# An RWKV token mixer with a ternary feed-forward layer: own orders for the first and last two steps

## The chip, the cores and the metric

One core of a Trainium2 chip runs the kernel as one program. Its engines are TensorE (PE, with its weight loads as PEld), VectorE (DVE), ScalarE (ACT), GpSimd (POOL) and SyncE (SP), which issues the DMA transfers. Each engine works through its own queue in the order in which it was written; waits on semaphores tie the queues together. The metric is the device time of one execution in microseconds, and less is better.

## The reference

The input is 8 sequences of 2048 tokens with 256 channels. Each token is mixed with the one before it, with three sets of coefficients; three products with Wk, Wv and Wr follow. A recurrence over time (WKV, in its numerically safe form with a running maximum) runs along k and v. Its result is gated and multiplied by Wo. After a residual sum and a layer norm comes a feed-forward layer whose weights are rounded to -1, 0 and 1 times a scale, with a layer norm ahead of each product. A residual sum and a layer norm end it.

```python
k = k_in @ Wk; v = v_in @ Wv; r = sigmoid(r_in @ Wr)
rwkv = wkv(time_decay, time_first, k, v)       # a scan over the tokens
x = layernorm(x + (r * rwkv) @ Wo)
h = gelu(layer_norm(x, ln1_g, ln1_b) @ ternary(w1).T + b1)
x = layernorm(x + layer_norm(h, ln2_g, ln2_b) @ ternary(w2).T + b2)
```

## The kernel before

The tokens are cut into 32 tiles of 512 (`NT` = 32, four tiles a sequence). A tile passes through three stages, one step of the software pipeline each. In step i the engines work on three or four tiles at once: on the recurrence of tile i, on the Wo product, the layer norm and the `up` product of tile i-1, on the `down` product of tile i-2, and on the final norm of tile i-3. So there are 35 steps, the first two without older tiles, the last three without younger ones. Every engine's order is written out by hand in a function `step(i, j)` (PE L404, ACT L585, DVE L823, POOL L972, SP L239) with conditions `here(i - 2)` and the like; `tail_step` (PE L385, ACT L558) holds the order when no new tile comes.

On PE a step is `att(i-1)` (Wo product, 16 f32 passes, L295), `kvr(i, 1)` (second half of the k, v, r products, L274), `down(i-2)` (four quarters of 128 tokens, each 8 x 3 matmuls, L345 to L349), `square_rows` (L305) and `sums` (L314), which add up u squared for the second norm, `turn_h(i-1)` (8 transposes, L284), `kvr(i+1, 0)` and `up(i-1)` (8 blocks of 4 matmuls into three banks of PSUM, L327 and L329). `kvr(i+1, 0)` may write the r bank only when ACT's `copy_sums` (L492) has read the sums from it.

On DVE the recurrence is `wkv_a` (a scan for the running maximum, L654, and dlt, L657), `density` (a pair of scans, L663), `steps_of_v`, `gate_arg`, `gaps` (a pair of scans, L682) and `wkv_c`, whose last instruction writes rwkv (L698). Between them stand `mix` (L715), `residual` (L733), `row_stats`, `low_h` (L721), `low_u` (L727), `stream` (L752, writes the residual stream) and `z_part` and `z_stats` of the final norm. ACT does the exponentials and gelus, `high_h`, `high_u` (L525, a bf16 copy u_hi of u), `squares` (L532), the copies out of PSUM and the final scaling `z_end` (L537). `low_u` subtracts u_hi from u; `down` uses u_hi twice and u_lo once as PE's weights. POOL makes differences of tokens (`diffs`, L913) and the small statistics: `rs_ln1`, `norm_h` (writes hn, L934), `rs_ln2` (L945 to L958), `rs_ln3`.

The feed-forward weights are prepared in the first two steps: `weight_abs` on ACT, `weight_sums` on PE, `weight_means`, `ternary_w1` and `norm_cols` on DVE in step 0, ahead of `density(0)`; `ternary_w2` in step 0 behind `gate_arg(0)`; `bias_cols`, `mean_rows` and `const_rows` on PE and `centre_w2`, `row_constants`, `w2_low` on DVE in step 1. PE's first instruction waits for all three matrices Wk, Wv and Wr (L441). The last tile's output is one transfer like all others (L253).

Of the kernel before, what the change touches and what calls it, by code (L numbers as in the profile page):

```python
# [49 lines left out]
NH = 4  # L50


def build(nc, x_in, x_by_channel, Wk, Wv, Wr, Wo, time_decay, time_first, mix_k, mix_v, mix_r,
# [13 lines left out]
    with ExitStack() as ctx:  # L67
# [101 lines left out]
        up_ready = sem("up_ready"); u_done = sem("u_done"); usq_done = sem("usq_done"); hi_done = sem("hi_done"); lo_done = sem("lo_done")  # L169
# [11 lines left out]
        w2_raw, w2_pos = flat_usq[:, 0:FC * H], flat_usq[:, FC * H:2 * FC * H]  # L181
        w2_tern = x1c[:, 1:3].rearrange("p j q h -> p (j q) h")
# [25 lines left out]
        def _(sp):  # L208
# [13 lines left out]
            for n, w in enumerate((Wk, Wv, Wr)):  # L222
                sp.dma_start(wkvr[:, n], w.rearrange("(c p) n -> p c n", p=P)).then_inc(ld_wkvr, 16)
# [15 lines left out]
            def step(i, j, b):  # L239
# [10 lines left out]
                if here(i - 3):  # L250
# [6 lines left out]
            sp.wait_ge(st_out, 16 * NT)  # L257

        @block.tensor
        def _(pe):  # L260
            def kvr(i, h):
                n = KC * i + h
                to_k, to_v, to_r = (0, dlt_done, k_ready), (1, v_done, v_ready), (2, tr_done, r_ready)
                for w, used, ready in (to_k, to_v, to_r):
                    if h == 0:
# [43 lines left out]
            def sums(i):  # L309
# [711 lines left out]
```

## Time and profile before

| what | us |
|---|---|
| median of 3 runs | 1221.22 (1220.55 to 1223.31) |
| the profiled execution | 1221.55 |
| its span, first to last instruction | 1219.8 |
| PE busy in the span | 1152.0 |
| DVE / ACT / POOL busy | 1068.3 / 986.8 / 443.8 |

Times in the rows below count from the start of the span. "L" and a number is a line of the kernel before. A step is read from the start of one `att` to the start of the next. An engine's idle time stands in brackets at the instruction that ended it, with what that instruction had waited for.

### The profile page before, as it was taken

The numbers are of one execution on the slowest core, as the hardware profiler recorded it, in microseconds if no ns is written. First come the engines' busy times: TensorE is split into PE (matmuls) and PEld (weight loads), VectorE is DVE, ScalarE is ACT, GpSimd is POOL, SyncE is SP. The second block draws the span as 40 slices with busy tenths as digits, with TensorE's granted clock in tenths as the row PEclk, the third lists the DMA queues.
The fourth block names the chain that finished last, engine by engine and source line by source line (L and its number), as shares of the span: only waits on it lengthen the run. The fifth ranks groups of instructions, "written<-read, shape, count | busy, mean of one in ns | idle before, by whom it ended". The sixth has DMA issues, their size and how long they took to land.

```text
span 1219.8 us, 18417 instructions
## 1 busy us (share of the span) xinstructions
PE 1152.0 (94%) x6466; PEld 717.1 (59%) x6466; DVE 1068.3 (88%) x1693; ACT 986.8 (81%) x1304; POOL 443.8 (36%) x684
## 2 busy tenths in 40 slices
PE   5499999999999999999999999999999999999874
PEld 2356566655656665565666566666656666665553
DVE  6898999999999999999989999998999999999642
ACT  4587888898888889888888888888888888898853
POOL 2102443323444433344443334434333443423222
PEclk9699999999999999999999999999999999999888
DMA  8010101111110111111011111111111111100000
GB/s 280 1 35 18 36 19 52 53 52 53 49 39 18 53 52 53 53 40 44 22 53 53 52 52 36 41 29 53 53 52 53 35 34 36 35 19 18 18 18 35
DMA packets 47084, 54.83 MB, mean 45 GB/s; under 512 B 3600, under 2 KB 38544, under 8 KB 46992
## 3 DMA queue, kind: packets, MB, share of 16 engines
q1 hardware_dynamic: 46992, 53.66, 14.5%
q8 instruction: 51, 0.84, 0.3%
q14 instruction: 41, 0.34, 0.1%
HBM read 36.88 MB, written 16.78 MB: 44 GB/s over the span
## 4 chain that ended last, share of the span: by engine, by line
PE 86%; DVE 3%; issue 2%; ACT 2%; POOL 1%; ACTq 0%; POOLq 0%; DVEq 0%
PE kvr_ps L274 25%; PE row_ps L345 9%; PE row_ps L349 9%; PE row_ps L347 9%; PE up_ps L327 9%; PE up_ps L329 9%; PE row_ps L295 8%; PE kvr_ps L305 4%; PE kvr_ps L314 2%; PE up_ps L284 2%; ACT L610 0%; DVE e L682 0%; DVE u_lo L727 0%; ACT u_hi L525 0%; ACT proj L518 0%
## 5 line engine op out<-in xcount | busy, mean ns | idle before, releaser
L274 PE MATMUL kvr_ps<-mixed,wkvr 128*128 128x512 f32 x768 | 350.8, 600 | 17.3 <-DMA wkvr<-in_L_attn_Wr 10.4
L345 PE MATMUL row_ps<-w_hi,u_hi 128*128 128x257 f16 x1024 | 282.5, 276 | 6.8 <-DVE u_lo L727 6.2
L349 PE MATMUL row_ps<-w_hi,u_lo 128*128 128x257 f16 x1024 | 280.0, 273 | 0.0
L347 PE MATMUL row_ps<-w_lo,u_hi 128*128 128x256 f16 x1024 | 278.1, 272 | 0.0
L274 PEld LDWEIGHTS kvr_ps<-mixed,wkvr 128*128 128x128 f32 x768 | 141.7, 191 | 182.5 <-issue 163.3
L913 POOL TENSOR_TENSOR diff<-xT 128x1024 f32<-128x1024 f32 x32 | 60.6, 1895 | 445.5 <-DVE u_lo L727 425.8
L327 PE MATMUL up_ps<-hT_hi,w_tern 128*128 128x512 bf16 x512 | 195.6, 382 | 4.9 <-DVE hT_lo L721 4.8
L329 PE MATMUL up_ps<-hT_lo,w_tern 128*128 128x512 f16 x512 | 195.5, 382 | 0.0
L499 ACT ACTIVATE u<-up_ps,b1f 128x512 f32<-128x512 f32 x256 | 168.4, 687 | 26.0 <-PE up_ps L329 20.1
L727 DVE TENSOR_TENSOR u_lo<-u,u_hi 128x2048 f16<-128x2048 f32 x64 | 145.4, 2272 | 18.5 <-ACT u_hi L525 18.5
L663 DVE TENSOR_TENSOR_SCAN hist<-e,hist 128x512 f32<-128x512 f32 x64 | 87.4, 1404 | 59.2 <-ACT e L469 59.2
L295 PE MATMUL row_ps<-wo,rwkv 128*128 128x256 f32 x512 | 118.2, 385 | 18.2 <-DVE rwkv L698 18.2
L715 DVE SCALAR_TENSOR_TENSOR mixed<-diff,tcol,xT 128x512 f32<-128x512 f32 x192 | 132.3, 744 | 0.1
L525 ACT ACTIVATE u_hi<-u 128x2048 bf16<-128x2048 f32 x64 | 121.9, 1905 | 2.9
L295 PEld LDWEIGHTS row_ps<-wo,rwkv 128*128 128x128 f32 x512 | 98.8, 193 | 35.8 <-issue 19.0
L532 ACT ACTIVATE usq<-u 128x2048 f32<-128x2048 f32 x64 | 118.2, 1893 | 0.0
L345 PEld LDWEIGHTS row_ps<-w_hi,u_hi 128*128 128x128 bf16 x1024 | 99.6, 97 | 28.9 <-issue 10.1
L347 PEld LDWEIGHTS row_ps<-w_lo,u_hi 128*128 128x128 bf16 x1024 | 101.4, 99 | 22.6 <-issue 9.9
L349 PEld LDWEIGHTS row_ps<-w_hi,u_lo 128*128 128x128 f16 x1024 | 98.7, 96 | 15.3
L480 ACT ACTIVATE hist<-hist 128x1024 f32<-128x1024 f32 x32 | 33.9, 1060 | 84.0 <-DVE hist L663 84.0
L327 PEld LDWEIGHTS up_ps<-hT_hi,w_tern 128*128 128x128 bf16 x512 | 50.4, 99 | 71.1 <-DVE hT_lo L721 13.3
L654 DVE TENSOR_TENSOR_SCAN hist<-td,hist,kvr_ps 128x512 f32<-128x512 f32 x64 | 81.8, 1277 | 9.2 <-PE kvr_ps L274 5.7
(113 smaller groups left out, 1917.9 us busy)
## 6 DMA issues: line engine op xcount, KB each, us to landing
x_tok<-in_hidden SPq DMA_DIRECT2D x32, 512.0 KB, 3.9
out<-z_tok SPq DMA_DIRECT2D x32, 512.0 KB, 3.2
xT<-in_hidden_by_channel SPq DMA_DIRECT2D x48, 256.5 KB, 4.5
xT<-in_hidden_by_channel SPq DMA_DIRECT2D x16, 256.0 KB, 4.3
u<-in_L_ffn_w SPq DMA_DIRECT2D x1, 1024.0 KB, 8.1
usq<-in_L_ffn_w SPq DMA_DIRECT2D x1, 1024.0 KB, 10.6
wkvr<-in_L_attn_Wk SPq DMA_DIRECT2D x1, 256.0 KB, 2.9
wkvr<-in_L_attn_Wv SPq DMA_DIRECT2D x1, 256.0 KB, 3.1
```

The lines of the kernel that those rows point to most:

```text
L274: m = pe.matmul(kvr_ps[:, w, :], wkvr[:, w, c, h * P:(h + 1) * P], mixed[:, w, c, :], start=(c == 0), stop=(c == KC - 1))
L295: m = pe.matmul(row_ps[:, g, q * H:(q + 1) * H], rwkv[:, c, t], wo[:, c, :], start=(c == 0), stop=(c == KC - 1))
L327: pe.matmul(up_ps[:, f % UP, :], w1_tern[:, c, f * P:(f + 1) * P], hT_hi[:, c, :], start=(c == 0), stop=False)
L329: m = pe.matmul(up_ps[:, f % UP, :], w1_tern[:, c, f * P:(f + 1) * P], hT_lo[:, c, :], start=False, stop=(c == KC - 1))
L345: pe.matmul(row_ps[:, q % 2, 0:H + 1], u_hi[:, f, t], w2_hi[:, f, :], start=(f == 0), stop=False)
L347: pe.matmul(row_ps[:, q % 2, 0:H], u_hi[:, f, t], w2_lo[:, f, :], start=False, stop=False)
L349: m = pe.matmul(row_ps[:, q % 2, 0:H + 1], u_lo[:, f, t], w2_hi[:, f, :], start=False, stop=(f == FC - 1))
L499: act.activation(u[:, f, :], up_ps[:, f % UP, :], ACT.Gelu, bias=b1f[:, f:f + 1]).then_inc(u_done, 1)
L525: act.activation(u_hi[:, f, :], u[:, f, :], ACT.Copy).then_inc(hi_done, 1)
L532: act.activation(usq[:, f, :], u[:, f, :], ACT.Square).then_inc(usq_done, 1)
L715: v.scalar_tensor_tensor(out=mixed[:, w, c, :], in0=diff[:, c, :], scalar=tcol[:, 2 + w, c:c + 1], in1=xT[:, j, c, 0:TOK], op0=ALU.mult, o ...
L727: v.tensor_tensor(u_lo[:, f, :], u[:, f, :], u_hi[:, f, :], ALU.subtract).then_inc(lo_done, 1)
```

## The change

- **First two steps.** Each engine has a `first_step` and a `second_step` of its own. Most of the preparation of w2 moves into the first: `scaled(w2_raw)` ahead of `density(0)`, `rounded` behind `gate_arg(0)`, `const_rows` and `mean_rows` on PE ahead of `att(0)`, with their results in a bank of up_ps; the preparation of w1 moves into the second. On SP five small loads of columns move ahead of w1 and w2. PE waits for Wk, Wv and Wr one by one, and first runs 24 products of `ones` (`warm_up`). On DVE `mix(0)` stands ahead of the decay columns; on POOL `diffs(2)` waits for rwkv(0).
- **Last two steps.** `last_step` and `after_last` on PE, `after_last` on ACT and DVE: three quarters of `down` ahead of `turn_h`, `stream(30)` ahead of `density(31)`, `low_h(30)` ahead of `gate_arg(31)`, both halves of `low_u` ahead of `residual(31)`.
- **The last tile's output** goes out in four transfers, each when ACT has scaled its quarter; `rs_ln2` and `z_part` of that tile run for quarters 0 to 2 and then for quarter 3.
- **u_hi** is no array of its own: it is the upper 16 bits of each f32 of u, read where they lie. `high_u` is gone. gelus of a tile wait until `down` of the tile before is through.
- **In every step** `sums` is four transposes of 128 x 128 in place of four products with a column of ones, `copy_sums` copies 16 values a partition and stands ahead of `gammas`, and `rs_ln2` has nine instructions in place of seven.

```diff
+        u_hi = u[:].rearrange("p c t -> p (c t)").bitcast(BF16).rearrange("p (c t s) -> p c t s", c=FC, s=2)[:, :, :, 1]
...
             for n, w in enumerate((Wk, Wv, Wr)):
-                sp.dma_start(wkvr[:, n], w.rearrange("(c p) n -> p c n", p=P)).then_inc(ld_wkvr, 16)
+                sp.dma_start(wkvr[:, n], w.rearrange("(c p) n -> p c n", p=P)).then_inc(ld_wkvr[n], 16)
+            for n, vec in enumerate((ln1_g, ln1_b)):
+                sp.dma_start(lncol[:, n, :], vec).then_inc(ld_cols, 16)
+            for n, vec in enumerate((b1, ln2_g, ln2_b)):
+                sp.dma_start(fcol[:, n, :], vec).then_inc(ld_cols, 16)
...
-            sp.wait_ge(st_out, 16 * NT)
+            for q in range(Q):
+                sp.wait_ge(fin_done, NT + q)
+                settled(sp)
+                sp.dma_start(out_rows[NT - 1, :, q], z_tok[:, q]).then_inc(st_out, 16)
+            sp.wait_ge(st_out, 16 * (NT - 1 + Q))
...
                 for q in range(Q):
-                    m = pe.matmul(kvr_ps[:, SUM_BANK, q:q + 1], sqrow[:, q * P:(q + 1) * P], ones[:, 0:1],
-                                  start=True, stop=True)
+                    m = pe.transpose(kvr_ps[:, SUM_BANK, q * P:(q + 1) * P], sqrow[:, q * P:(q + 1) * P], ident[:])
...
+            def warm_up():
+                pe.wait_ge(s_ones, 1)
+                for n in range(WARM):
+                    pe.matmul(row_ps[:, 1, 0:P], ones[:], ones[:], start=True, stop=True)
+
+            def first_step():
+                kvr(0, 1)
+                weight_sums()
+                kvr(1, 0)
+                const_rows()
+                mean_rows()
+
+            def second_step():
+                pe.wait_ge(wo_done, 1)
+                pe.wait_ge(w_mean, 1)
+                att(0)
+                kvr(1, 1)
+                bias_cols()
+                pe.wait_ge(s_ident, 1)
+                turn_h(0)
+                up(0, 0, 3)
+                kvr(2, 0)
+                up(0, 3, FC)
...
+            def last_step(i):
+                att(i - 1)
+                kvr(i, 1)
+                down(i - 2, 0, 3)
+                turn_h(i - 1)
+                down(i - 2, 3, Q)
+                square_rows(i - 2)
+                up(i - 1, 0, 6)
+                sums(i - 2)
+                up(i - 1, 6, FC)
+
+            def after_last(i):
+                att(i - 1)
+                down(i - 2, 0, 3)
+                turn_h(i - 1)
+                down(i - 2, 3, Q)
+                square_rows(i - 2)
+                up(i - 1, 0, 6)
+                sums(i - 2)
+                up(i - 1, 6, FC)
+                down(i - 1, 0, 2)
+                square_rows(i - 1)
+                down(i - 1, 2, 3)
+                sums(i - 1)
+                down(i - 1, 3, Q)
...
             def gelus(i, f0, f1):
                 if later(i):
-                    act.wait_ge(lo_done, 2 * i)
+                    act.wait_ge(down_ready, Q * i)
...
+                persists(i)
+                if here(i + 1):
+                    copy_sums(i - 2)
+                gammas(i)
+                if here(i + 1):
+                    high_h(i - 1)
...
+            def after_last(i):
+                squares(i - 2, 0)
+                squares(i - 2, 1)
+                copy_down(i - 2, 0)
+                copy_down(i - 2, 1)
+                high_h(i - 1)
+                copy_down(i - 2, 2)
+                copy_down(i - 2, 3)
+                z_end(i - 3)
+                gelus(i - 1, 0, 3)
+                copy_rows(i - 2)
+                gelus(i - 1, 3, 6)
+                copy_sums(i - 2)
+                gelus(i - 1, 6, FC)
+                squares(i - 1, 0)
+                squares(i - 1, 1)
+                copy_down(i - 1, 0)
+                copy_down(i - 1, 1)
+                copy_rows(i - 1)
+                copy_down(i - 1, 2)
+                copy_sums(i - 1)
+                z_end(i - 2)
+                copy_down(i - 1, 3)
+                z_end(i - 1)
...
             def low_u(i, part):
                 f = slice(part * FC // 2, (part + 1) * FC // 2)
-                v.wait_ge(hi_done, 2 * i + part + 1)
+                v.wait_ge(u_done, FC * i + FC // 2 * (part + 1))
+                if later(i):
+                    v.wait_ge(down_ready, Q * i)
                 v.tensor_tensor(u_lo[:, f, :], u[:, f, :], u_hi[:, f, :], ALU.subtract).then_inc(lo_done, 1)
...
+            def first_step():
+                wkv_a(0, 1)
+                mix(1, 1, 0, 3)
+                weight_means()
+                norm_cols()
+                scaled(w2_raw, 1, w2_cut)
+                density(0)
+                steps_of_v(0, 0)
+                gate_arg(0)
+                rounded(w2_tern.rearrange("p c h -> p (c h)"), w2_raw, w2_cut, w2_tern_done)
+                gaps(0)
+                wkv_c(0, 0)
+                wkv_a(1, 0)
+                centre_w2()
+                row_constants()
+
+            def second_step():
+                residual(0, 0, 0)
+                residual(0, 0, 1)
+                row_stats(0, 0)
+                wkv_a(1, 1)
+                ternary_w1()
+                mix(2, 2, 0, 1)
+                density(1)
+                low_h(0)
+                bias_consts()
...
+            def after_last(i, j):
+                low_u(i - 2, 0)
+                low_u(i - 2, 1)
+                residual(i - 1, (j - 1) % JT, 0)
+                residual(i - 1, (j - 1) % JT, 1)
+                row_stats(i - 1, (j - 1) % JT)
+                z_part(i - 3, (j - 3) % JT, 0, Q)
+                z_stats(i - 3)
+                low_h(i - 1)
+                stream(i - 1, (j - 1) % JT)
+                low_u(i - 1, 0)
+                low_u(i - 1, 1)
+                z_part(i - 2, (j - 2) % JT, 0, Q)
+                z_stats(i - 2)
+                z_part(i - 1, (j - 1) % JT, 0, 3)
+                z_part(i - 1, (j - 1) % JT, 3, Q)
+                z_stats(i - 1)
...
             v.wait_ge(ld_w, 16 * 5)
+            mix(0, 0, 0, 3)
...
                 if here(i + 1):
+                    if at(i, 1):
+                        g.wait_ge(rwkv_done, 1)
...
-                if here(i - 2):
-                    rs_ln2(i - 2)
+                if at(i, NT + 1):
+                    rs_ln2(NT - 1, 0, 3)
+                    rs_ln2(NT - 1, 3, Q)
+                elif here(i - 2):
+                    rs_ln2(i - 2, 0, Q)
```

## Rows read from the trace of the kernel before

**Rows 1.** The page, part 1: busy us (share of the span) x instructions.

```profile
PE 1152.0 (94%) x6466; PEld 717.1 (59%) x6466; DVE 1068.3 (88%) x1693; ACT 986.8 (81%) x1304; POOL 443.8 (36%) x684
```

**Rows 2.** Stretches: us, busy us (x instructions) by engine, clock, DMA share, GB/s.

```profile
80.00:1117.60 1037.60, 1028.32 (x5802) 639.62 (x5801) 952.79 (x1506) 879.72 (x1157) 401.60 (x605) 1.00 0.14 42
1117.60:1154.40 36.80, 32.45 (x190) 20.50 (x189) 27.64 (x48) 29.41 (x40) 11.84 (x20) 0.91 0.04 15
1154.40:1204.90 50.50, 41.25 (x297) 29.22 (x295) 21.76 (x44) 28.77 (x40) 12.95 (x24) 0.93 0.06 22
1204.90:1219.80 14.90, 0.01 (x1) 0.00 (x0) 3.37 (x12) 2.46 (x5) 3.88 (x11) 0.61 0.10 36
```

**Rows 3.** Waits, 300 to 1100 us: who <- for whom: us, times, longest.

```profile
DVE hist L663 <- ACT e L469: 42.2, 23, 1.8
...
DVE x_tok L733 <- PE row_ps L295: 5.7, 23, 0.6
```

**Rows 4.** Timeline of PE over one middle step: start, us, instruction, [idle before].

```profile
1010.53 3.62 PE L295 MATMUL row_ps<-wo,rwkv 128*128 128x256 f32 x16
...
1019.14 0.27 PE L345 MATMUL row_ps<-w_hi,u_hi 128*128 128x257 f16 x1
...
1029.83 1.92 PE L305 MATMUL kvr_ps<-usq,ones 128*32 128x512 f32 x16
1031.68 1.09 PE L284 MATMUL up_ps<-ident,hn 128*128 128x128 f32 x8
1032.69 1.05 PE L314 MATMUL kvr_ps<-ones,sqrow 128*128 128x1 f32 x8
1033.60 3.68 PE L274 MATMUL kvr_ps<-mixed,wkvr 128*128 128x512 f32 x8
1037.51 1.95 PE L274 MATMUL kvr_ps<-mixed,wkvr 128*128 128x512 f32 x4 [0.23 <-issue]
...
1046.21 1.03 PE L295 MATMUL row_ps<-wo,rwkv 128*128 128x256 f32 x4
```

**Rows 5.** Timeline: scan pairs on DVE in steps 2 and 29, POOL and ACT beside.

```profile
98.14 2.46 DVE L663 TENSOR_TENSOR_SCAN hist<-e,hist 128x512 f32<-128x512 f32 x2 [5.20 <-ACT e L469]
...
1026.31 2.77 DVE L663 TENSOR_TENSOR_SCAN hist<-e,hist 128x512 f32<-128x512 f32 x2 [1.84 <-ACT e L469]
1026.91 0.97 POOL L965 TENSOR_SCALAR rs<-mv 128x4 f32<-128x4 f32 x1
...
1035.37 2.45 DVE L682 TENSOR_TENSOR_SCAN e<-hist,gap_end,e 128x512 f32<-128x512 f32 x2
...
1037.25 0.17 ACT L492 ACTIVATE sq_tok<-kvr_ps 128x4 f32<-128x4 f32 x1
```

**Rows 6.** Timeline of the first two steps.

```profile
10.45 12.02 PE L274 MATMUL kvr_ps<-mixed,wkvr 128*128 128x512 f32 x24 [10.45 <-DMA wkvr<-in_L_attn_Wr]
18.06 1.90 POOL L913 TENSOR_TENSOR diff<-xT 128x1024 f32<-128x1024 f32 x1 [11.37 <-DMA xT<-in_hidden_by_channel]
46.14 6.06 PE L295 MATMUL row_ps<-wo,rwkv 128*128 128x256 f32 x16 [18.21 <-DVE rwkv L698]
...
81.78 1.67 DVE L752 SCALAR_TENSOR_TENSOR x1c<-x_tok,rs,const_row 128x256 f32<-128x256 f32 x4
```

**Rows 7.** Timeline of the last steps.

```profile
1144.96 0.61 PE L327 MATMUL up_ps<-hT_hi,w_tern 128*128 128x512 bf16 x1 [4.35 <-DVE hT_lo L721]
...
1168.88 1.97 PE L284 MATMUL up_ps<-ident,hn 128*128 128x128 f32 x8 [4.15 <-POOL hn L934]
...
1188.40 1.91 ACT L525 ACTIVATE u_hi<-u 128x2048 bf16<-128x2048 f32 x1
...
1192.69 0.28 PE L345 MATMUL row_ps<-w_hi,u_hi 128*128 128x257 f16 x1 [2.23 <-DVE u_lo L727]
...
1205.61 0.20 POOL L945 TENSOR_SCALAR rs<-proj 128x4 f32<-128x4 f32 x1 [7.13 <-ACT proj L518]
...
1216.45 0.37 SPq L253 DMA_DIRECT2D out<-z_tok  x1
```

More of the change, by code:

```diff
@@ L50 @@
 NH = 4
+WARM = 24
 def build(nc, x_in, x_by_channel, Wk, Wv, Wr, Wo, time_decay, time_first, mix_k, mix_v, mix_r,
@@ L445, in _ @@
+            first_step()
+            second_step()
+            for i in range(2, NT - 1):
+                step(i)
+            last_step(NT - 1)
+            after_last(NT)
         @block.scalar
@@ new lines, in weight_scales, with w2_high @@
+                act.activation(wo[:], wo[:], ACT.Copy, scale=0.25).then_inc(wo_done, 1)
+            def w2_high():
+                act.wait_ge(w2_centred, 1)
+                act.activation(w2_hi[:, :, 0:H], w2_full, ACT.Copy).then_inc(w2_hi_done, 1)
+            def first_step():
+                values(0, 0, 1)
+                clamps(0, 1)
+                gates(0, 0, 1)
+                act.preload_act_table_set("natural_log_exp_and_others")
+                weights(0)
+                bias_blocks()
+                ln_den(0)
+                act.preload_act_table_set("gelu_and_others")
+                persists(0)
+                gammas(0)
+                weight_scales()
+                values(1, 1, 0)
+                gates(1, 1, 0)
@@ new lines, in second_step @@
+            def second_step():
+                w2_high()
+                clamps(1, 0)
+                values(1, 1, 1)
+                clamps(1, 1)
+                gates(1, 1, 1)
+                act.preload_act_table_set("natural_log_exp_and_others")
+                weights(1)
+                act.wait_ge(ln_cols, 1)
+                high_h(0)
+                ln_den(1)
+                act.preload_act_table_set("gelu_and_others")
+                act.wait_ge(b1_done, 1)
+                gelus(0, 0, 2)
+                persists(1)
+                gammas(1)
+                gelus(0, 2, 3)
+                values(2, 2, 0)
+                gates(2, 2, 0)
+                gelus(0, 3, FC)
@@ L643, in _ @@
             gates(0, 0, 0)
+            clamps(0, 0)
             weight_abs()
-            steps(step, act)
+            first_step()
+            second_step()
+            for i in range(2, NT):
+                step(i, i % JT)
+            after_last(NT)
         @block.vector
@@ new lines, in second_step @@
+            def second_step():
+                residual(0, 0, 0)
[7 more added lines that the diff above has]
+                bias_consts()
+                steps_of_v(1, 1)
+                gate_arg(1)
+                mix(2, 2, 1, 3)
+                gaps(1)
+                wkv_c(1, 1)
+                wkv_a(2, 0)
+                w2_low()
+                v.wait_ge(const_done, 1)
+                stream(0, 0)
@@ L889, in _ @@
             v.wait_ge(carried, 1)
-            mix(0, 0, 0, 3)
             wkv_a(0, 0)
-            steps(step, v)
+            first_step()
+            second_step()
+            for i in range(2, NT):
+                step(i, i % JT)
+            after_last(NT, NT % JT)
         @block.gpsimd
```

345 lines of the change are left out of this document (114 added, 231 removed).

## The prediction

> **What bounds the kernel now.** I read the page's first line, then the stretches of the span, then the waits and the order of one middle step. TensorE (PE) is busy 94% of the span, but that is a mean [rows 1]. By stretches, PE fills 1028.3 of 1037.6 us from 80.0 to 1117.6, and in the last 102.2 us it lacks 28.5 us, 14.9 of them in one piece behind its last matmul [rows 2]. At the start it waits 10.45 us for a load and 18.21 us for rwkv ahead of the first Wo product [rows 6]. So three stages have three limits. At both ends the limit is a chain that crosses the engines. In the middle a step takes 46.21 - 10.53 = 35.68 us [rows 4] and two rings are almost equally long: PE's own work, and a ring of VectorE (DVE) with ScalarE (ACT) in it. DVE's waits there are 42.2/23 = 1.83 us a step for ACT's exp, which belong to its own ring (dlt, clamps, exp, density), and only 5.7/23 = 0.25 us a step for PE [rows 3]. So if PE alone became faster, a step could fall to 35.43 us and no further.
>
> **Middle steps.** Four edits touch them.
> (a) `sums` as 4 transposes. Today 8 passes take 33.60 - 32.69 = 0.91 us; 8 transposes of the same width take 32.69 - 31.68 = 1.01 us [rows 4], so 4 take 0.5: PE gains 0.41.
> (b) `copy_sums` ahead of `gammas`. Today PE's r product waits 0.23 us for it [rows 4]; it will be done about 2 us sooner and the wait goes. PE's ring is then 35.68 - 0.41 - 0.23 = 35.04, below DVE's 35.43.
> (c) `high_u` goes: 2 x 1.91 us of ACT a step [rows 7]. ACT has idle time in the middle (880 of 1037.6 us busy) and `low_u` does not wait for it there, so it is worth nothing in the middle.
> (d) u_hi is read in place, a 16-bit value every 4 bytes, as PE's weights and by `low_u`. No row shows such a load. 96 `down` matmuls start over 29.83 - 19.14 = 10.69 us, 0.111 each, with contiguous 16-bit weights. The nearest row with a 4-byte pitch is the 4-byte weights of `sums`: one column a pass, so nothing but loads, at 0.91/8 = 0.114 each [rows 4]. If that is the price, 64 loads a step add 64 x 0.003 = 0.2 us, inside the 0.39 us by which PE's ring is now the shorter. I take nothing; the upper end, a load that nothing hides, is rival 3. `low_u` already has an f32 operand; I take its time as unchanged.
> What takes the place of (b)? `copy_sums` releases nine small GpSimd (POOL) instructions, `rs_ln2` (it grows by two). Today they start behind the `gaps` scans: that pair starts at 1035.37, `copy_sums` only at 1037.25 [rows 5]. Moved, they start with the scans. A scan pair with two SBUF inputs that has POOL's small instructions beside it is on record: `density` takes 2.77 us in a middle step against 2.46 alone, and POOL's instruction 0.97 [rows 5]. The 0.31 us lies in DVE's ring: 35.43 + 0.31 = 35.74. So the 0.25 is eaten and I forecast a middle step unchanged: 0 us over 28 steps, from -7 (no collision) to +5 (0.2 a step).
> The Trainium skill, page "SBUF — State Buffer", section "Who interferes with whom", says that GpSimd and VectorE share a port pair as an exclusive lock, taken for a whole instruction, also when VectorE has two SBUF inputs against GpSimd's reads. By that rule each scan waits for at most one POOL instruction, which is rival 2 below; by the `density` row the middle is unchanged.
>
> **Head.** What counts is when DVE leaves step 1, at `stream(0)`'s end, 81.78 + 1.67 = 83.45 [rows 6], because step 2 then waits for DVE.
> Start: PE waits until 10.45 for Wr, the last of three matrices, then runs four passes at half clock. Afterwards it waits for Wk alone, and 24 f32 `ones` products keep it busy from about 1 us. They are 48 passes of 128 columns; a 512-column pass takes 0.43 at full clock and 0.86 at half, so a quarter is 0.11 or 0.215 and they end between 7 and 11.4; I take 8.4. With `mix(0)` first on DVE, k(0) is there about 3 us sooner. But `mix(1)` needs POOL's diff, which waits for xT(1) until 18.06 [rows 6], and five small loads of 0.43 to 0.47 us issue each now stand on SP's queue ahead of w1, w2 and xT(1): 0 to 2.4 us later. `mix(1)` (4.06) thus ends at 24.0 to 26.4 against 25.1. The early gain is spent there.
> Next DVE drops ternary_w1 (5.3 us) before `density(0)` for one pass over w2 (1.28): `density(0)` 2.5 to 4.9 sooner, rwkv(0) 3.7 to 6.1 sooner (40.0 to 42.4, was 46.1). PE then has const_rows and mean_rows ahead of `att(0)`. const_rows follows an idle PE, so at half clock it takes what `att(0)` takes now, about 5.9 [rows 6], from w2's rounding at 33.9 to 36.2; mean_rows 3.7. `att(0)` starts at 43.5 to 45.8, runs at full clock (3.6) and ends 2.6 to 4.8 us sooner. Step 1 gains no more: ternary_w1 (3.7 to 5.3) comes in, centre_w2 and row_constants (2.8) go out. `stream(0)` ends 1 to 4 us sooner; I take -2.5. The two new PE waits in first_step hold `att(0)` behind mean_rows, which is where half the gain goes.
>
> **Tail**, in the old trace's time, with step 31's `att(30)` at 1117.58.
> 1. PE sits 4.35 us before `up(30)` [rows 7], since `low_h(30)` stands behind `gaps`. New: down(29) starts at 1126.2; three quarters at 2.67 end at 1134.2, transposes 1135.3, last quarter 1138.0, squares 1139.9. high_h ends at 1136.2, low_h at 1138.5: `up` starts at 1139.9, at full clock. `stream(30)` fills DVE's 1.83 us wait for exp. But ACT's gelus stand behind persists and gammas (1144.1), and only three banks of up_ps exist, so `up` ends at 1149.6. `att(31)` starts there: 4.8 us sooner than 1154.37.
> 2. DVE does low_u(30) 1149.4 to 1154.0, residuals 1155.2, row_stats 1157.2; today 1163.1. Three quarters of down(30) run meanwhile, 1154.7 to 1162.8. POOL's answer (5.8 us today) comes at 1163.0, so the transposes start there against 1168.88 [rows 7]; last quarter 1166.8, squares 1168.7, `up(31)` with sums to 1176.1 against 1187.4: 11.3 sooner.
> 3. Today PE's first down quarter of tile 31 waits until 1192.69, for high_u (1.91) and low_u (2.29) behind the last gelu [rows 7]. New: last gelu 1177.0, low_u 1179.3. PE ends at 1191.2 against 1204.9.
> 4. Behind PE 14.9 us stand now: POOL's chain from 1205.61, DVE, POOL, ACT, and 1219.8 - 1216.45 = 3.35 us for the store [rows 7]. New: `rs_ln2` has two instructions more (2.94 + 0.56 = 3.5) and runs twice on POOL, first from 1189.1; the fourth part ends at 1196.2. Then z 0.45, stats and aggregation 2.0, rs_ln3 1.8, z_end 2.1, store about 2.5: end at 1205.3. The fourth part's `rs_ln2` queues behind the first's, which costs about 1 us; output in parts hides only some of the store.
> Tail: 1219.8 - 1205.3 = 14.5 sooner; -11 if the hand-overs between engines that I left out add up, -16 if the idle-clock pieces also vanish.
>
> **Sum.** -2.5 + 0 - 14.5 = -17.0 us. The profiled execution took 1221.55 (span 1219.8 plus 1.75), the median of the runs is 1221.22; from the median 1204.2.
>
> **Rivals.**
> 1. The middle gains too: `rs_ln2` does not slow the `gaps` scans, 28 x 0.25 = 7 us more: 1197. For it: today's `gaps` pairs beside POOL's first two instructions take 2.45. Against: these start in the pair's last 0.2 us.
> 2. The middle loses: each of the two `gaps` scans waits for a whole POOL instruction of 0.20 us [rows 7], 35.43 + 0.40 = 35.83, so 0.15 x 28 = 4 us: 1208. For it: the nine start together with the scans, in every step. Against: beside more POOL work the `density` pair loses only 0.31.
> 3. Slower: weight loads at a 4-byte pitch are not hidden. It decides from PE's spare 0.39 us a step: 0.39/64 = 6 ns a load. Each further ns costs 64 x 28 = 1.8 us, so from about 16 ns on the gain of 17 is gone. Fully bare, a load costs 0.114: 64 x 0.114 = 7.3 us on 35.04, a step of 42.3 and a time of about 1204 + 32 x 6.9 = 1425. For it: no contiguous row bounds it. Against: 4-byte weights show 0.114 as a whole pass, hidden under `att`'s passes.
> 4. The new tail order does not do what it says: hn(31) still comes late because POOL or DVE hold each other up, so steps 2 and 3 keep only the 4.8 and the high_u part: about 1213.
>
> **How the numbers follow.** Forecast 0.55, rival 1 0.15, rival 2 0.12, rival 4 0.10, rival 3 0.08. Bounds: -5 -7 -16 gives 1193, -0.5 +5 -11 gives 1214.7. The range 1194 to 1214 leaves out rival 3 and about a tenth of the rest. Within 0.2% (2.4 us, about what a measurement of this kernel can tell from no change) lies only a small part of rival 4 and of rival 3: 0.03. Slower 0.08, faster 0.89.
>
> **What would show it.** Right: middle steps of 35.4 to 35.8 us with `gaps` pairs near 2.75 and PE idle 0.3 to 0.7 us a step; no wait for `copy_sums`; `att(1)` some 4 us sooner, `stream(0)`'s end 1 to 4; `up(30)` without the 4.35; PE's end about 14 us nearer to the start of step 31. Wrong: `down` starts more than 0.117 apart (rival 3), steps of 35.0 (PE, not DVE, was the ring), `mix(1)` not waiting for xT(1), or turn_h(31) still idle before hn.

## The result, and the profile after

The kernel after takes **1193.62 us** (1193.17 to 1194.32) against 1221.47 for the kernel before on the same chip: ratio 0.977, 95% interval 0.976 to 0.979. The forecast was 1204.2, with a range of 1194 to 1214. The sign was right; the gain is 27.9 us where 17.0 were forecast, and the time lies just outside the range, on its fast side. The profiled execution has a span of 1191.5 us, 28.3 less than before.

The page's line on the engines (answers [rows 1]; busy us, share of the span, instructions):

```profile
PE 1137.2 (95%) x6354; PEld 705.5 (59%) x6386; DVE 1063.6 (89%) x1693; ACT 882.1 (74%) x1240; POOL 517.5 (43%) x757
```

The stretches (answers [rows 2]; us, then busy us of PE, weight loads, DVE, ACT, POOL, then PE's clock, DMA share, GB/s). The borders are the starts of `att(0)`, `att(1)`, of step 31 (`att(30)`), of `att(31)`, and about PE's end:

```profile
0.00:42.20 42.20, 32.63 (x118) 22.01 (x119) 30.11 (x44) 25.51 (x41) 6.72 (x15) 0.92 0.64 203
42.20:76.70 34.50, 26.19 (x112) 13.88 (x112) 29.84 (x40) 21.07 (x26) 9.76 (x9) 0.80 0.00 1
76.70:1105.60 1028.90, 1011.21 (x5657) 623.37 (x5685) 951.04 (x1507) 784.68 (x1099) 464.45 (x663) 1.00 0.15 43
1105.60:1137.00 31.40, 29.38 (x185) 19.35 (x185) 27.64 (x49) 23.92 (x32) 10.58 (x15) 1.00 0.00 1
1137.00:1178.00 41.00, 37.43 (x287) 26.85 (x287) 21.47 (x44) 24.48 (x39) 20.92 (x40) 1.00 0.08 27
1178.00:1191.50 13.50, 0.34 (x4) 0.05 (x1) 3.46 (x12) 2.46 (x5) 5.04 (x16) 0.71 0.23 78
```

Where the 28.3 us went is read from the starts of `att` (PE's first instruction of a step) in the two timelines:

| stretch | before | after | difference | forecast |
|---|---|---|---|---|
| head: start to `att(2)` | 117.74 | 114.65 | -3.1 | -2.5 |
| 28 middle steps: `att(2)` to `att(30)` | 999.84 | 990.91 | -8.9 | 0 |
| tail: `att(30)` to the end | 102.22 | 85.94 | -16.3 | -14.5 |

So head and tail came within 2.4 us of their forecasts and a gain of 8.9 us in the middle was missed. A middle step is 35.34 us (before 35.68). What PE, DVE and POOL do in one such step (start, us, instruction, [idle before <- releaser]; answers [rows 4] and [rows 5]):

```profile
1013.65 2.18 POOL L1011 TENSOR_SCALAR hn<-x_tok,rs 128x256 f32<-128x256 f32 x4 [0.24 <-POOL rs L1003]
1015.31 2.77 DVE L705 TENSOR_TENSOR_SCAN hist<-e,hist 128x512 f32<-128x512 f32 x2 [1.84 <-ACT e L487]
1015.92 0.97 POOL L1046 TENSOR_SCALAR rs<-mv 128x4 f32<-128x4 f32 x1
1021.69 0.66 PE L319 MATMUL kvr_ps<-ident,sqrow 128*128 128x128 f32 x4
1022.18 5.32 PE L279 MATMUL kvr_ps<-mixed,wkvr 128*128 128x512 f32 x12
1023.89 0.17 ACT L511 ACTIVATE sq_tok<-kvr_ps 128x16 f32<-128x16 f32 x1
1024.24 0.27 POOL L1022 TENSOR_SCALAR rs<-proj 128x4 f32<-128x4 f32 x1 [3.52 <-ACT sq_tok L511]
1024.37 2.45 DVE L724 TENSOR_TENSOR_SCAN e<-hist,gap_end,e 128x512 f32<-128x512 f32 x2
1024.47 1.17 POOL L1023 TENSOR_TENSOR sq_pair<-sq_tok 128x8 f32<-128x8 f32 x1
1025.71 1.10 POOL L1025 TENSOR_TENSOR rs<-sq_pair 128x4 f32<-128x4 f32 x1
1026.77 0.19 POOL L1026 TENSOR_TENSOR rs<-rs 128x4 f32<-128x4 f32 x1
1027.96 0.38 PE L334 MATMUL up_ps<-hT_lo,w_tern 128*128 128x512 f16 x1 [0.46 <-DVE hT_lo L763]
```

Three things stand there. The k, v and r passes run unbroken, the wait of [rows 4] is gone. POOL's `rs_ln2` (L1022 on) starts with the `gaps` scans (L724), exactly the collision that the prediction foresaw; but the pair still takes 2.45, and POOL pays: instructions that take 0.20 alone (as L1026 does, at the pair's end) take 1.17 and 1.10. And PE now waits 0.46 for `low_h`: it follows DVE.

The waits, 300 to 1100 us (answers [rows 3]; who <- for whom, us, times, longest):

```profile
DVE hist L705 <- ACT e L487: 42.3, 23, 1.8
...
PE up_ps L334 <- DVE hT_lo L763: 10.6, 23, 0.5
```

DVE's wait for PE's `att` (0.25 us a step in [rows 3]) has no line any more; what is left on DVE is its own ring through exp.

Head and tail (answers [rows 6] and [rows 7]):

```profile
1.08 8.00 PE L392 MATMUL row_ps<-ones 128*128 128x128 f32 x48 [1.08 <-POOL ones L976]
8.93 2.31 PE L279 MATMUL kvr_ps<-mixed,wkvr 128*128 128x512 f32 x5
18.30 1.89 POOL L990 TENSOR_TENSOR diff<-xT 128x1024 f32<-128x1024 f32 x1 [11.66 <-DMA xT<-in_hidden_by_channel]
33.64 5.28 PE L374 MATMUL up_ps<-x1c 128*128 128x256 f32 x16 [6.53 <-DVE x1c L827]
79.03 1.67 DVE L796 SCALAR_TENSOR_TENSOR x1c<-x_tok,rs,const_row 128x256 f32<-128x256 f32 x4
...
1132.21 0.39 PE L332 MATMUL up_ps<-hT_hi,w_tern 128*128 128x512 bf16 x1 [1.86 <-ACT u L518]
1142.05 0.28 PE L350 MATMUL row_ps<-w_hi,u 128*128 128x257 f16 x1 [1.46 <-DVE x_tok L777]
1150.34 1.09 PE L289 MATMUL up_ps<-ident,hn 128*128 128x128 f32 x8 [0.17 <-POOL hn L1011]
1166.49 0.28 PE L350 MATMUL row_ps<-w_hi,u 128*128 128x257 f16 x1 [1.78 <-DVE u_lo L771]
1176.09 0.19 POOL L1022 TENSOR_SCALAR rs<-proj 128x3 f32<-128x3 f32 x1 [2.27 <-ACT sq_tok L511]
1182.79 0.48 DVE L806 SCALAR_TENSOR_TENSOR z_tok<-proj,rs,x1c 128x256 f32<-128x256 f32 x1 [0.64 <-POOL rs L1039]
```

`att(0)` starts at 42.21 instead of 46.14, `stream(0)` at 79.03 instead of 81.78. In the tail the wait of 4.35 us in [rows 7] for `low_h(30)` is gone and that of 4.15 for `norm_h` is 0.17; what comes up in their place is small (1.86 for a gelu, 1.46 for a residual, 1.78 for `low_u`).

### The profile page after: what moved, and what is told of

It is laid out like the page before. It is cut to its first block and busy times, and to the rows that moved or that the text cites. A ratio compares the mean times of both kernels' runs of the same rounds, so it can differ in the third digit from the quotient of the medians.

```text
span 1191.5 us, 18253 instructions
## 1 busy us (share of the span) xinstructions
PE 1137.2 (95%) x6354; PEld 705.5 (59%) x6386; DVE 1063.6 (89%) x1693; ACT 882.1 (74%) x1240; POOL 517.5 (43%) x757
## 5 line engine op out<-in xcount | busy, mean ns | idle before, releaser
L279 PE MATMUL kvr_ps<-mixed,wkvr 128*128 128x512 f32 x768 | 340.3, 593 | 1.0 <-DVE mixed L757 1.0
L350 PE MATMUL row_ps<-w_hi,u 128*128 128x257 f16 x1024 | 281.8, 275 | 5.3 <-DVE u_lo L771 3.3
L352 PE MATMUL row_ps<-w_lo,u 128*128 128x256 f16 x1024 | 277.5, 271 | 0.0
L334 PE MATMUL up_ps<-hT_lo,w_tern 128*128 128x512 f16 x512 | 195.6, 382 | 14.8 <-DVE hT_lo L763 14.5
L518 ACT ACTIVATE u<-up_ps,b1f 128x512 f32<-128x512 f32 x256 | 174.9, 687 | 36.2 <-PE up_ps L334 35.7
L332 PE MATMUL up_ps<-hT_hi,w_tern 128*128 128x512 bf16 x480 | 183.6, 382 | 3.4 <-ACT u L518 1.9
L771 DVE TENSOR_TENSOR u_lo<-u 128x2048 f16<-128x2048 f32 x64 | 145.4, 2273 | 7.2 <-ACT u L518 7.0
L300 PE MATMUL row_ps<-wo,rwkv 128*128 128x256 f32 x512 | 115.7, 379 | 0.0
L350 PEld LDWEIGHTS row_ps<-w_hi,u 128*128 128x128 bf16 x1024 | 99.5, 97 | 26.7 <-issue 8.0
L352 PEld LDWEIGHTS row_ps<-w_lo,u 128*128 128x128 bf16 x1024 | 101.1, 99 | 22.1 <-issue 9.9
L469 ACT ACTIVATE vh<-kvr_ps 128x512 f32<-128x512 f32 x64 | 37.8, 591 | 79.8 <-PE kvr_ps L279 79.8
```

The costliest lines, as they stand in the source:

```text
L279: m = pe.matmul(kvr_ps[:, w, :], wkvr[:, w, c, h * P:(h + 1) * P], mixed[:, w, c, :], start=(c == 0), stop=(c == KC - 1))
L300: m = pe.matmul(row_ps[:, g, q * H:(q + 1) * H], rwkv[:, c, t], wo[:, c, :], start=(c == 0), stop=(c == KC - 1))
L332: pe.matmul(up_ps[:, f % UP, :], w1_tern[:, c, f * P:(f + 1) * P], hT_hi[:, c, :], start=(c == 0), stop=False)
L334: m = pe.matmul(up_ps[:, f % UP, :], w1_tern[:, c, f * P:(f + 1) * P], hT_lo[:, c, :], start=False, stop=(c == KC - 1))
L350: pe.matmul(row_ps[:, q % 2, 0:H + 1], u_hi[:, f, t], w2_hi[:, f, :], start=(f == 0), stop=False)
L352: pe.matmul(row_ps[:, q % 2, 0:H], u_hi[:, f, t], w2_lo[:, f, :], start=False, stop=False)
```

## The experiments

Two questions: what did the middle gain come from, and why did the foreseen collision not eat it? Times are medians, to be held against 1193.62 for the kernel after (e12, which starts from the kernel before, against that one). The runs come from four chips, on which the kernel before takes 1222.28 (e1 to e4), 1222.00 (e5 to e8), 1222.46 (e9 to e11) and 1222.75 us (e12), against 1221.47 in the measurement above. So a difference of about 1 us between two times shows little by itself; the step, the usual length of a middle step in the profile, tells more.

| run | edit | us | middle step |
|---|---|---|---|
| e1 | after, norm_h's factor first | 1184.04 | 35.04 |
| e2 | after, rs_ln3 behind density | 1194.12 | 35.34 |
| e3 | both | 1183.87 | 35.04 |
| e4 | after, both edits to the squares undone | 1204.38 | 35.70 |
| e9 | after, only the transposes undone | 1195.53 | 35.34 |
| e10 | after, only the early copy undone | 1203.29 | 35.68 |
| e12 | before, early copy alone | 1211.22 | 35.34 |
| e5 | e1, exp wait filled | 1171.49 | 34.66 |
| e11 | after, high_u back | 1201.19 | 35.36 |
| e7 | after, old order in step 31 | 1197.58 | 35.34 |
| e8 | after, one store at the end | 1195.54 | 35.35 |
| e6 | after, no warm-up | 1194.62 | 35.34 |

### Who costs density its 0.31 us (e1 to e3)

The prediction read 2.77 - 2.46 = 0.31 off [rows 5] and laid it on POOL's small instructions that run beside the `density` pair. In the rows above another instruction stands beside its start: the four `norm_h` pieces (L1011) end at 1015.83, half a microsecond into the pair.

**e1**, POOL computes what `norm_h` needs first (in short form; `stream` then waits for `rs1_done`):

```diff
-    rs1[0] = ...; rs1[1] = ...; rs1[4] = ...
-    rs1[2:4] = pow(rs1[0:2], nhalf)            -> rs1_done
+    rs1[1] = ...; rs1[4] = ...
+    rs1[3] = pow(rs1[1], nhalf)
     rs1[5] = rs1[4] * rs1[3]                   -> shift1_done
     norm_h
+    rs1[0] = ...; rs1[2] = pow(rs1[0], nhalf)  -> rs1_done
```

> In every step GpSimd computes only the factor that norm_h needs ahead of norm_h (two small instructions, a pow of four columns instead of eight); the factor for stream comes behind norm_h. norm_h's last piece should then end about 1 us earlier (a small instruction 0.3 and half of the pow, 1.76 - 1.01 = 0.75), ahead of the density pair instead of 0.5 us into it. Theory A (the first density scan waits for a norm_h piece that is already running): the density pair falls from 2.77 to 2.46 us, VectorE's ring from 35.34 to 35.03 us, PE's ring of 35.04 takes over, so a middle step is 35.05 to 35.10 and the time 1193.6 - 28 x 0.27 = 1186. Theory B (the small rs_ln3 instructions beside the scans cost the 0.31, as the prediction put it): they are still there, and more of them; the pair stays at 2.77 or grows, a step stays at 35.34 and the time at 1193.6.

**e2**, `rs_ln3` later (in steps that have a `density`):

```diff
+    g.wait_ge(den_done, KC * (i + 1))
     rs_ln3(i - 3)
```

> GpSimd's rs_ln3 waits until the density pair is over; norm_h stays where it is. Theory A (a running norm_h piece holds the first scan): nothing changes, pair 2.77 us, step 35.34, time 1193.6. Theory B (the small rs_ln3 instructions slow the scans): the pair falls to 2.46, a step to 35.05 and the time to 1186.

**e3**, both edits:

> norm_h ends earlier and rs_ln3 waits for the end of the density pair. Theory A: as with norm_h earlier alone, pair 2.46 us, step 35.05 to 35.10, time 1186. Theory B: as with rs_ln3 late alone, the same 1186. If both mechanisms hold in part, only this kernel reaches 2.46 and is the faster of the three.

Timeline of POOL and DVE in e1, then in e2:

```profile
583.72 2.18 POOL L1016 TENSOR_SCALAR hn<-x_tok,rs 128x256 f32<-128x256 f32 x4 [0.24 <-POOL rs L1002]
586.26 1.01 POOL L1008 TENSOR_TENSOR rs<-rs,nhalf 128x4 f32<-128x4 f32 x1
586.40 2.46 DVE L705 TENSOR_TENSOR_SCAN hist<-e,hist 128x512 f32<-128x512 f32 x2 [1.84 <-ACT e L487]
587.76 1.10 POOL L1052 TENSOR_SCALAR rs<-mv 128x4 f32<-128x4 f32 x1
```

```profile
589.86 2.17 POOL L1011 TENSOR_SCALAR hn<-x_tok,rs 128x256 f32<-128x256 f32 x4 [0.24 <-POOL rs L1003]
591.52 2.76 DVE L705 TENSOR_TENSOR_SCAN hist<-e,hist 128x512 f32<-128x512 f32 x2 [1.84 <-ACT e L487]
594.50 1.09 POOL L1046 TENSOR_SCALAR rs<-mv 128x4 f32<-128x4 f32 x1 [2.46 <-DVE hist L705]
```

Theory A holds, theory B falls. In e1 `norm_h` ends at 585.90, ahead of the pair: 2.46, in each of the middle steps, although small POOL instructions run beside it, one of them (L1052) stretched to 1.10. In e2 nothing of `rs_ln3` is left beside the pair and it still takes 2.76. e3 adds nothing to e1. The middle of e1 is 982.52 us against 990.91, 8.4 of its 9.6 us; the rest lies in head and tail.

So it is the instruction that starts second that pays. A scan that starts while a `norm_h` piece of 0.56 us is running is late by 0.31; a POOL instruction that comes while the scan runs is stretched, from 0.20 to 1.10. The Trainium skill, page "SBUF — State Buffer", section "Who interferes with whom", states this as an exclusive lock for whoever issues first, held for the whole instruction; on who pays, this case's traces agree, with 0.31 us on DVE in one order and about 0.9 us on POOL in the other.

On how much, the traces differ from it as far as the ends in a profile go, and what is measured decides. The scan of the kernel after has 0.52 us of the piece ahead of it and loses 0.31; in e5, further down, it has 0.44 and loses 0.23. In all 334 pairs, of twelve traces, that start with 0.3 to 0.55 us of a piece still to run, the loss is 0.21 us less than that rest, to within 0.01. And not every running instruction holds a scan: in e1 POOL's `pow` of four columns (L1008) starts 0.15 us ahead of the scan and runs 0.87 us into it, and that first scan takes 1.28 us, as it does with nothing beside it; so it is in 29 other steps of e1. In the kernel after, the first instruction of `rs_ln2` likewise has 0.14 us to run when the `gaps` pair starts, and the pair takes 2.45. What makes the difference, the 256 columns of a piece against four or the kind of instruction, no run here separates.

### What the step of 35.68 us was made of (e4, e9, e10, e12)

**e4** takes back both edits to the squares, **e9** the transposes (`copy_sums` reads four sums again), **e10** the place of `copy_sums`; **e12** makes the move of `copy_sums` alone, in the kernel before.

```diff
# e9, in e4 too
-    m = pe.transpose(kvr_ps[:, SUM_BANK, q*P:(q+1)*P], sqrow[:, q*P:(q+1)*P], ident[:])
+    m = pe.matmul(kvr_ps[:, SUM_BANK, q:q+1], sqrow[:, q*P:(q+1)*P], ones[:, 0:1], ...)
# e10, in e4 too; e12 is the same move the other way, in before
     persists(i)
-    copy_sums(i - 2)
     gammas(i)
     high_h(i - 1)
+    copy_sums(i - 2)
```

> The kernel after with its two edits to the squares undone: sums again as four f32 products with a column of ones, copy_sums again behind gammas and high_h; all else (no high_u, u's high part in place, head, tail) stays. If these two edits carry the whole gain of the middle: PE's ring is 35.04 + 0.41 + 0.23 = 35.68 again, a middle step 35.68 and the time 1193.6 + 28 x 0.34 = 1203.1. If the gain came from ACT's lost high_u or from u's high part in place instead: step 35.34, time 1193.6.

> Of the two edits to the squares only the early copy_sums: sums is again four f32 products. Theory P (the prediction's: PE's own ring set the step of 35.68, made of 0.41 for sums and 0.23 for the wait; DVE's ring of 35.34 is next): PE's ring is 35.04 + 0.41 = 35.45, time 1193.6 + 28 x 0.11 = 1196.7. Theory M (a ring through all engines set it: gate_arg on VectorE, persists, gammas, high_h and copy_sums on ACT, the r passes, up and att on PE, residual to density on VectorE; the length of sums is not in it): the early copy alone breaks it, and PE's own work, 34.66 where PE never waits, plus 0.43 is still below 35.34: step 35.34, time 1193.6.

> Of the two edits to the squares only the four transposes: copy_sums stands behind gammas and high_h again. Theory P: PE's ring is 35.04 + 0.23 = 35.27, below VectorE's 35.34: step 35.34, time 1193.6. Theory M: PE comes to its r passes 0.4 us sooner and waits 0.4 us longer for copy_sums, the ring through all engines is as long as before: step 35.68 to 35.70, time 1203 to 1204.

> The kernel before with one edit: copy_sums between persists and gammas instead of behind gammas and high_h; sums (four products), high_u, head and tail as before. Theory M (the ring through all engines set the 35.68): the step is VectorE's own ring, 35.34 to 35.37, and the time 1222.2 - 28 x 0.33 = 1213. Theory P (PE's own ring): 35.68 less the wait of 0.23, 35.45, and the time 1216.

Theory M holds in all four. Undoing both gives 35.70 (e4). Undoing the transposes alone leaves the step at 35.34 (e9), undoing the place alone brings the whole 35.68 back (e10), and in the kernel before the moved line alone gives 35.34, its middle 990.63 us (e12; 1211.22 against 1222.75 on its chip). The rows of e10, ACT and PE:

```profile
1032.77 1.32 ACT L530 ACTIVATE dlt<-dlt,gbias 128x512 f32<-128x512 f32 x2
1033.99 1.24 ACT L494 ACTIVATE hT_hi<-up_ps,g1w 128x512 bf16<-128x512 f32 x2
1035.13 0.17 ACT L511 ACTIVATE sq_tok<-kvr_ps 128x16 f32<-128x16 f32 x1
1035.40 1.95 PE L279 MATMUL kvr_ps<-mixed,wkvr 128*128 128x512 f32 x4 [0.75 <-issue]
```

DVE's wait for `att` in e10, 300 to 1100 us, and then PE's second k, v and r passes in e12:

```profile
DVE x_tok L776 <- PE row_ps L300: 5.0, 21, 0.3
```

```profile
1027.13 5.40 PE L274 MATMUL kvr_ps<-mixed,wkvr 128*128 128x512 f32 x12
```

PE's r passes wait for `copy_sums`, that stands behind `gammas` and `high_h` on ACT, these behind `gate_arg` on DVE, and DVE waits for `att`, which comes behind the r passes: 5.0 us in 21 steps of e10, and not in e12 or in the kernel after, where the passes run unbroken. Where `sums` is 0.4 us shorter, PE just waits longer: 0.75 instead of the 0.23 of [rows 4]. So the transposes are worth nothing in the middle here and the move of one line is worth all of it. (Behind e5, where PE's own work sets the step, they could count; no run here shows that.)

The median of e9 is 1.9 us above that of the kernel after, its values reach from 1193.53 to 1196.4, and the profiled execution has a span of 1191.7. Step 31 is 0.4 us longer there (31.78 against 31.41), and on its chip the kernel before is 1.0 us slower too; where the rest comes from, the profile does not show.

### What comes next in the middle (e5)

The edit on DVE, on top of that of e1:

```diff
     z_stats(i - 3)
+    mix(i + 1, (j + 1) % JT, 0, 1)
     density(i)
     steps_of_v(i, j)
-    mix(i + 1, (j + 1) % JT, 0, 1)
     gate_arg(i)
```

> The kernel with norm_h earlier, and besides VectorE makes the first two mix products of the next tile (1.41 us) ahead of density, in its wait for ACT's exp (42.3/22 = 1.92 us a step), instead of behind it. Theory A (the middle is VectorE's ring by now and PE has about 0.4 us a step to spare: 0.35 us ahead of up's second product and small gaps): VectorE's ring loses 1.41 us, gets back about 0.7 as a wait for persists, PE's ring of about 34.65 sets the step, 28 x 0.39 = 11 us less: 1173. Rival (a VectorE product with two inputs in SBUF and a norm_h piece hold each other up): norm_h, which lies beside these products then, ends 0.5 to 1.4 us later and reaches into density again; step 35.3 or more, 1190 or more.

The window and the waits of e5, 300 to 1080 us, and one step:

```profile
300.00:1080.00 780.00, 779.72 (x4415) 484.40 (x4414) 740.97 (x1170) 605.81 (x859) 426.56 (x545) 1.00 0.15 44
```

```profile
DVE e L724 <- issue: 14.5, 23, 0.6
DVE hist L705 <- ACT e L487: 8.0, 22, 0.4
```

```profile
577.17 3.13 POOL L1017 TENSOR_SCALAR hn<-x_tok,rs 128x256 f32<-128x256 f32 x4 [0.24 <-POOL rs L1003]
577.93 1.56 DVE L757 SCALAR_TENSOR_TENSOR mixed<-diff,tcol,xT 128x512 f32<-128x512 f32 x2
579.85 2.69 DVE L705 TENSOR_TENSOR_SCAN hist<-e,hist 128x512 f32<-128x512 f32 x2 [0.36 <-ACT e L487]
```

A step is 34.66 us, the time 1171.49: 0.959 of before (0.958 to 0.960), the best of all the kernels here. PE is busy 779.72 of 780 us, so 34.66 is PE's own work in this order, and filling waits gains no more. The rival's collision takes place too (`norm_h` 3.13 instead of 2.18, the products 1.56 instead of 1.41, `density` 2.69), but DVE is no longer the bound and it costs nothing.

### The parts of head and tail (e6, e7, e8, e11)

**e11**, u's high part written by ACT again (in short form; the waits of the kernel before come back with it):

```diff
+    act.activation(u_hi[:, f, :], u[:, f, :], ACT.Copy)     # high_u, two halves, behind the 5th and the last gelu
-    u_hi = (u as 16-bit values)[..., 1]
```

> u's high part is again a tile of its own that ACT writes in two pieces (1.91 us each), for VectorE and PE to read contiguously. By the prediction nothing changes in the middle: step 35.34 and down's 96 starts over 10.69 us as with the 16-bit values read in place; in the tail the last piece stands ahead of low_u(31) (1.9 us) and the first one among the gelus of up(31) and up(30) (1 us or more each): 3.8 us later, 1197.4. Rival (the strided loads do cost PE or VectorE something): down's starts come closer than 0.111 us or low_u takes less than 2.27 us, the step gets shorter, and the time is 1195 or less.

The step is 35.36 (35.34 in the kernel after), `down`'s first and last start lie 10.49 us apart in both kernels (1008.19 to 1018.68 here, 1008.06 to 1018.55 in the kernel after), `low_u` takes 2.27 in both, and one weight load of u's high part takes 97 ns (first use) and 99 ns (second) in both. So reading a 16-bit value every 4 bytes costs PE and DVE nothing. The price of `high_u` is twice what was expected, 7.6 us in all; in the profiles, 7.1 of it stands behind the start of `att(30)` and 0.7 in the middle steps. PE's waits in the tail of e11:

```profile
1145.43 0.39 PE L350 MATMUL row_ps<-w_hi,u_hi 128*128 128x257 f16 x1 [4.65 <-DVE x_tok L795]
...
1170.08 0.27 PE L350 MATMUL row_ps<-w_hi,u_hi 128*128 128x257 f16 x1 [2.04 <-DVE u_lo L789]
```

The first is the one that the expectation left out: `high_u` of tile 30 holds `low_u(30)`, behind which the residual of tile 31 stands on DVE, and `down(30)` starts 3.2 us later after `att(31)` than in the kernel after (4.65 against 1.46 of waiting).

**e7**, step 31 in the order of the other steps (PE's part of the edit; ACT and DVE go back as well):

```diff
-    down(29, 0, 3); turn_h(30); down(29, 3, Q); square_rows(29); up(30, 0, 6); sums(29); up(30, 6, FC)
+    down(29, 0, Q); square_rows(29); turn_h(30); sums(29); up(30, 0, FC)
```

> Step 31 has the order of the other steps on PE, ACT and VectorE (all of down(29), squares, transposes; high_h behind gammas; gaps ahead of low_h; stream last). The prediction's point 1 of the tail: PE sits about 4.35 us ahead of up(30) again and att(31) comes 4.8 us later; as everything behind follows on one chain, the end does too: 1198.4. Rival (the chain behind att(31) has slack of its own, since PE waits there for norm_h(31) and low_u anyway): 2 us or less of it arrive, 1195.6.

```profile
1133.05 0.39 PE L332 MATMUL up_ps<-hT_hi,w_tern 128*128 128x512 bf16 x1 [4.70 <-DVE hT_lo L753]
```

The wait of [rows 7] is back (4.70), `att(31)` comes 36.03 us after `att(30)` instead of 31.41, and 4.0 of these 4.6 us arrive at the end (3.8 in the two profiles). The rival's slack is there, but small.

**e8**, one store, one `rs_ln2` (and one `z_part` for all four quarters):

```diff
-    rs_ln2(NT - 1, 0, 3); rs_ln2(NT - 1, 3, Q)
+    rs_ln2(NT - 1, 0, Q)
-    for q in range(Q): sp.dma_start(out_rows[NT - 1, :, q], z_tok[:, q])
+    sp.dma_start(out_rows[NT - 1], z_tok[:])
```

> The last tile's rs_ln2 once for all four parts, and its output in one transfer. rs_ln2 can start at the last copy of proj and ends about 0.4 us sooner, the four z products stand behind it (0.75 us later in all), and the store costs 3.35 us behind z_end as in the kernel before instead of 2.2: 1.9 us later, 1195.5. Rival (nothing is hidden, the two rs_ln2 cost what the parts gain): 1193.6.

It costs 1.9 us, as expected, and 2.2 in the two profiles behind the start of `att(30)`. The parts pay in two places. From the end of `z_end` to the end of the span it is 2.2 us in the kernel after and 3.4 in e8; and `z_end` starts 1.0 us later in e8 (1188.19 against 1187.22), where all four z products stand behind `rs_ln2`.

**e6**, `WARM = 0`:

> The 24 products of ones ahead of the first k product are left out. As the prediction has it, what is gained ahead of step 1 is spent in mix(1)'s wait for xT(1): the first k, v and r passes run at half clock and end up to 2.6 us later (six passes, 0.43 each), but rwkv(0) and att(0) come at most 0.5 us later: 1193.6 to 1194.1. Rival (the first chain carries through): att(0) and the end 2 to 2.6 us later, 1196.

The median is 1.0 us higher, between the two, but the values overlap (1194.07 to 1195.24, and 1193.17 to 1194.32 for the kernel after), so this price is not shown. What the profile shows is the chain. The passes run at half speed (4.61 us for five, against 2.31), and what was not seen is the other way to `density(0)`: `mix(1)` moves by only 0.11, but dlt(0,1) comes 2.36 us later, and `density(0)` then waits for exp instead of following `mix(1)` and the pass over w2:

```profile
8.40 4.61 PE L279 MATMUL kvr_ps<-mixed,wkvr 128*128 128x512 f32 x5 [8.40 <-DVE mixed L757]
...
27.32 1.28 DVE L705 TENSOR_TENSOR_SCAN hist<-e,hist 128x512 f32<-128x512 f32 x1 [0.79 <-ACT e L487]
```

That is 0.98 later than the 26.34 of the kernel after, and clear of the scatter: over the eleven kernels with the same head `density(0)` starts between 25.91 and 26.34. The start of `att(0)` scatters more, between 41.68 and 43.21 (43.26 in e6). Not the loads do that but TensorE's clock: `const_rows` starts between 33.21 and 33.64 in the eleven and takes 5.13 to 6.64 us. From 37.5 to 39.0 the granted clock is 1.00 in the kernel after, where `const_rows` takes 5.28, and 0.50 in e1, where it takes 6.64; PE was idle ahead of it in both, for 6.53 and 4.84 us.

## Why the prediction was right or wrong, step by step

**The middle, (b) and the collision: the step that failed.** The 0.25 us of DVE's wait did go, and 35.43 as DVE's ring was right (35.34 measured; the two residuals, back to back now, give the other 0.09). The step that failed is the one that reads the `density` row: "the 0.31 us lies in DVE's ring: 35.43 + 0.31 = 35.74. So the 0.25 is eaten". The difference of 0.31 in [rows 5] is real, but its cause was the `norm_h` piece that was already running, not the small instructions beside (e1, e2). The row of [rows 5] that was laid beside the pair, 0.97 for a small POOL instruction, showed who paid in that overlap: POOL. The rival "the middle gains too" is what happened: it gave 7 us, and the middle gave 8.9. Its argument, that today's `gaps` pair beside POOL's first instructions takes 2.45, was the better row: the pair takes 2.45 in the kernel after too, so what the collision adds to DVE's ring is 0, not 0.31. Rival 2, which charged the pair 0.40, falls by the same row.

**The middle, (a) and the 35.04.** That PE's ring becomes the shorter was right, the sum behind it was not. Transposes are 0.42 shorter (0.91 to 0.49), as forecast, and worth nothing (e9). The wait of 0.23 in [rows 4] cost more than it says: up to the next `up`, the second k, v and r passes take 5.70 us from start to start in the kernel before (from 1033.60 in [rows 4]) and 5.15 in e5, where nothing holds them, a difference of 0.55. PE's own work is 34.66 (e5), not 35.04. The 35.68 was no ring of PE's own: it ran through copy_sums on ACT (e10, e12). What limits next, DVE at 35.34, was named rightly. The rows behind the 5.70 and the 5.15, of the kernel before and of e5:

```profile
1039.30 0.38 PE L327 MATMUL up_ps<-hT_hi,w_tern 128*128 128x512 bf16 x1
```

```profile
586.64 5.32 PE L279 MATMUL kvr_ps<-mixed,wkvr 128*128 128x512 f32 x12
591.79 0.38 PE L332 MATMUL up_ps<-hT_hi,w_tern 128*128 128x512 bf16 x1
```

**(c) and (d).** Nothing in the middle, as forecast: with both undone the step is 35.36 against 35.34. The rival of bare weight loads falls (e11).

**Head: -2.75 for `stream(0)` against -2.5.** `mix(1)` does wait for xT(1); the five small loads ahead cost 0.24 of the 0 to 2.4 left open. `density(0)` came 4.9 us sooner, the upper end; const_rows took 5.28 (5.9 forecast, at half clock; the granted clock was 0.50 only from 33.3 to 36.0 and 1.00 from 37.5 on), mean_rows 3.62. `att(0)` is 3.9 sooner, and step 1, with ternary_w1 in it, gives back 0.8 of that (34.50 against 33.70). "The early gain is spent there" holds for `mix(1)`, but not for `density(0)` without the warm-up (e6). With a scatter of 1.5 us in the start of `att(0)`, that the size came out so well is partly luck.

**Tail: -16.3 against -14.5.** In the old trace's time (12.02 us on), `up(30)` starts at 1139.8 (1139.9 forecast), `att(31)` at 1149.0 (1149.6), turn_h(31) at 1162.4 (1163.0), PE ends at 1190.4 (1191.2): the order was followed almost to the letter, each hand-over a little quicker, and rival 4 falls. The last microsecond lies behind PE: the first `rs_ln2` starts at 1188.1, not 1189.1, so that the fourth part's z starts at 1194.8, not 1196.2, and the end is 1203.5, not 1205.3.

## What to carry to other kernels

Where two engines contend, ask which instruction is already running when the other starts, and read from a row who waited. Here a `norm_h` piece that was still running cost the scan 0.31 us, a small instruction that came later cost it nothing and was itself stretched, and a running `pow` cost it nothing either. So find the instruction that holds the other and move it out of the way of the start; do not charge everything that lies beside.

A nearly full engine is not the bound as long as it waits once a step. Follow the wait around all engines before making that engine's work shorter: one moved line in that ring (0.34 us a step) was worth all of the gain in the middle, and the shorter work none. After each such step the next ring is the one to fill: the wait for exp, known from the first view of the waits, held another 11 us of middle steps (e5 against e1).

## What the runs showed of the hardware

- Between a DVE scan with two inputs in SBUF and a POOL piece of 256 columns, whichever starts second waits. The scan is late by what is left of the piece less 0.21 us (0.31 for 0.52; 334 pairs in twelve traces); small POOL instructions behind it take 1.10 instead of 0.20. A POOL `pow` of four columns that was already running, with 0.87 us to go, did not hold the scan (1.28 us, as alone; e1).
- Two DVE products that meet four `norm_h` pieces (e5): the first product waits for the running piece (0.89 instead of 0.74 us), the next piece then waits for both products (1.50 instead of 0.56), although the second product starts later than it.
- 16-bit weights at a pitch of 4 bytes load as fast as contiguous ones: 97 and 99 ns a load, and 96 `down` products start over 10.49 us, either way (e11).
- An idle note of 0.23 us ahead of four f32 passes stood for 0.55 us of lost time: against a step that never waits, start to start is the better measure.
- A small POOL instruction hardly depends on its width (0.19 us for one column as for four, in the tail of the kernel after), but pow does: 0.63 us for one column, 0.87 for three, 1.03 for four and 1.76 for eight. In e1 the pow ahead of `norm_h` takes 1.13 instead of 1.76, which is more than half of the 1.03 us by which `norm_h` moved ahead of the scan.
